# Reading x in eight transfers on two queues, and moving a one-hot comparison, at the start of a perceiver layer

### What does this kernel compute?

```python
x = x + xattn(layernorm(x), ctx, lens, ...)   # rmsnorm(.) @ W_in + b_in, plus scanned rows of ctx
x = x + attn(layernorm(x), w_qkv, ...)        # local attention, windows of 256, 16 heads
x = x + ffn(layernorm(x), Wg, W1, b1, W2, b2) # 8 experts, top 2, hidden size 1024

# xattn:
h = rmsnorm(embeds, g_res) @ W_in + b_in
h_patch = rmsnorm(patch_embeds, g_init)
bidx = cumsum(patch_lens, axis=1) - 1         # boundaries from the lengths
boundary_mask = zeros.at[bidx].set(1)
plug = clip(cumsum(boundary_mask, axis=1) - 1, 0, plen - 1)
return scan(h_patch)[plug] + h
```

### Which lines change?

x is read as eight transfers, one tile each, the even tiles on SP's queue and the odd ones on ScalarE's, each with a semaphore of its own. The lengths go first on ScalarE's queue. The rows b_in and g_init go to SP's queue between the two transfers of ctx; b_v, b_out, b_qk and w_gate go to the end of SP's first list. g_res stays on ScalarE's queue, behind x, with its own semaphore. oh_hi is compared after the first hnT_lo and no longer between the two square roots' VectorE steps.

```diff
-            lens_v = lens_in.rearrange("b (p j) -> p b j", p=P)
-            sp.dma_start(lens_i[:], lens_v).then_inc(lens_loaded, 16)
-            for b in range(B):
-                sp.dma_start(x_res[:, b * LT:(b + 1) * LT, :], x_rows[:, b * LT:(b + 1) * LT, :]).then_inc(x_loaded[b], 16)
+            for i in range(0, NT, 2):
+                sp.dma_start(x_res[:, i, :], x_rows[:, i, :]).then_inc(x_loaded[i], 16)
             sp.dma_start(w_in_sb[:], w_in.rearrange("(j p) d -> p j d", p=P)).then_inc(w_in_loaded, 16)
             for b in range(B):
                 sp.dma_start(ctx_sb[:, b * LT:(b + 1) * LT, :],
                              ctx_in[b, 0:L, :].rearrange("(k p) d -> p k d", p=P)).then_inc(ctx_loaded[b], 16)
+                if b == 0:
+                    sp.dma_start(b_in_row[:], b_in.partition_broadcast(P)).then_inc(rows_loaded, 16)
+                    sp.dma_start(g_init_row[:], g_init[0:D].partition_broadcast(P)).then_inc(rows_loaded, 16)
             sp.dma_start(w_out_sb[:], w_out.rearrange("(k p) n -> p k n", p=P)).then_inc(w_out_loaded, 16)
             for k in range(DC):
                 sp.dma_start(wq_raw[k][:], w_qkv[k * P:(k + 1) * P, :]).then_inc(wq_loaded[k], 16)
+            sp.dma_start(b_v_row[:], b_qkv[2 * D:3 * D].partition_broadcast(P)).then_inc(cols_loaded, 16)
+            sp.dma_start(b_out_row[:], b_out.partition_broadcast(P)).then_inc(cols_loaded, 16)
+            sp.dma_start(b_qk_col[:], b_qkv[0:2 * D].rearrange("(k p) -> p k", p=P),
+                         allow_slow_non_contiguous=True).then_inc(cols_loaded, 16)
+            sp.dma_start(w_gate_sb[:], w_gate.rearrange("(k p) e -> p k e", p=P)).then_inc(gate_loaded, 16)
...
         @block.scalar
         def _(act):
-            act.dma_start(b_in_row[:], b_in.partition_broadcast(P)).then_inc(rows_loaded, 16)
-            act.dma_start(g_init_row[:], g_init[0:D].partition_broadcast(P)).then_inc(rows_loaded, 16)
-            act.dma_start(g_res_col[:], g_res.rearrange("(k p) -> p k", p=P), allow_slow_non_contiguous=True).then_inc(rows_loaded, 16)
...
+            act.dma_start(lens_i[:], lens_in.rearrange("b (p j) -> p b j", p=P)).then_inc(lens_loaded, 16)
+            for i in range(1, NT, 2):
+                act.dma_start(x_res[:, i, :], x_rows[:, i, :]).then_inc(x_loaded[i], 16)
+            act.dma_start(g_res_col[:], g_res.rearrange("(k p) -> p k", p=P), allow_slow_non_contiguous=True).then_inc(g_res_loaded, 16)
             act.wait_ge(var_ready, 1)
             act.activation(sd[:], var_eps[:], ACT.Sqrt).then_inc(rooted, 1)
 
-            act.wait_ge(rows_loaded, 48)
+            act.wait_ge(g_res_loaded, 16)
...
             for i in range(NT):
-                if i % LT == 0:
-                    dve.wait_ge(x_loaded[i // LT], 16)
+                dve.wait_ge(x_loaded[i], 16)
                 own.step(dve.bn_stats(bn[:, i, :], x_res[:, i, :]))
...
-            dve.wait_ge(consts2, 6)
-            dve.tensor_tensor(oh_hi[:], cell_hi[:].unsqueeze(2).to_broadcast([P, B * NJ, 16]),
-                              iota16[:].unsqueeze(1).to_broadcast([P, B * NJ, 16]), ALU.is_equal).then_inc(onehots, 1)
             dve.wait_ge(rooted, 2)
             own.then(dve.reciprocal(tmp8[:], sd[:]))
...
+            dve.wait_ge(consts2, 6)
             for b in range(B):
                 keep_hnT_lo(b)
+                if b == 0:
+                    dve.tensor_tensor(oh_hi[:], cell_hi[:].unsqueeze(2).to_broadcast([P, B * NJ, 16]),
+                                      iota16[:].unsqueeze(1).to_broadcast([P, B * NJ, 16]), ALU.is_equal).then_inc(onehots, 1)
```

More of the change, by code:

```diff
@@ L280, in perceiver_layer @@
         sum_dram = nc.dram_tensor("sum_rows", (T + (LATE + 1) * P, D), F32, kind="Internal").ap()
-        x_loaded, h_used = [sem("x_loaded0"), sem("x_loaded1")], sem("h_used")
+        x_loaded, h_used = [sem(f"x_loaded{i}") for i in range(NT)], sem("h_used")
         lens_loaded, ctx_loaded = sem("lens_loaded"), [sem("ctx_loaded0"), sem("ctx_loaded1")]
-        w_in_loaded, rows_loaded = sem("w_in_loaded"), sem("rows_loaded")
+        w_in_loaded, rows_loaded, g_res_loaded = sem("w_in_loaded"), sem("rows_loaded"), sem("g_res_loaded")
         consts, consts2 = sem("consts"), sem("consts2")
@@ L514, in _ @@
             pool.iota(iota32[:], [[1, 32]], base=0, channel_multiplier=0, **exact).then_inc(consts2, 1)
-            pool.wait_ge(rows_loaded, 48)
+            pool.wait_ge(rows_loaded, 32)
             for n, i in enumerate(ORDER):
@@ L936, in _ @@
                                      ALU.mult).then_inc(scales_ready, 1)
-            dve.wait_ge(rows_loaded, 48)
+            dve.wait_ge(g_res_loaded, 16)
             for k in range(DC):
```

### What does the profiler show before the change?

One profiled execution on the slowest core, in us unless ns is written; L12 is line 12 of the kernel. 1 busy time (PEld: TensorE's weight loads), 2 busy tenths in 40 slices (PEclk: granted clock), 3 DMA queues, 4 the chain that ended last, 5 costly groups with the idle time before them and its releaser, 6 DMA issues.

```text
span 567.2 us, 10494 instructions
## 1 busy us (share of the span) xinstructions
PE 468.6 (83%) x3130; PEld 366.5 (65%) x3131; DVE 342.4 (60%) x516; ACT 210.2 (37%) x252; POOL 144.8 (26%) x164
## 2 busy tenths in 40 slices
PE   0786896999998999996179999999999999999500
PEld 0564654878775565885057888787888888877400
DVE  3939766684784777887856566664266655633110
ACT  0776552311115556433033555541155524412010
POOL 1438045000000222103120354322235442111232
PEclk9997988999999999996569999999999999999755
DMA  8950002100000000595167889889378986864476
GB/s 275 391 229 1 1 0 103 46 2 1 1 1 1 2 2 2 201 318 194 51 215 255 270 258 255 271 242 289 93 208 257 261 269 168 250 218 95 113 181 191
DMA packets 35737, 87.67 MB, mean 155 GB/s; under 512 B 5264, under 2 KB 5264, under 8 KB 35664
## 3 DMA queue, kind: packets, MB, share of 16 engines
q1 hardware_dynamic: 27616, 72.95, 37.7%
q0 software_dynamic: 5376, 12.06, 10.4%
q10 hardware_dynamic: 2704, 2.12, 1.4%
HBM read 74.54 MB, written 14.68 MB: 157 GB/s over the span
## 4 chain that ended last, share of the span: by engine, by line
PE 51%; DVE 19%; ACT 10%; DMA 8%; issue 6%; SPq 2%; PEldq 1%; ACTq 0%; POOLq 0%; DVEq 0%; POOL 0%
PE bank L1650 13%; PE head_banks L1676 13%; ACT probsT L777 5%; DVE neg_max L1070 4%; DMA w_raw<-in_L_ffn_W_dram 4%; DVE w_lo L1095 4%; PE head_banks L1477 3%; PE head_banks L1503 3%; PE bank L1463 3%; ACT w_hi L788 3%; PE bank L1452 3%; PE bank L1372 2%; PE head_banks L1695 2%; DMA x_res<-in_x_dram 2%; DMA x_rows<-x 1%
## 5 line engine op out<-in xcount | busy, mean ns | idle before, releaser
L1095 DVE TENSOR_TENSOR w_lo<-w_raw,w_hi 128x2048 f32 (+1 forms) x32 | 72.5, 2291 | 17.3 <-ACT w_hi L788 17.1
L1676 PE MATMUL head_banks<-w_hi,hT_hi 128*128 x152 | 62.1, 409 | 3.4 <-DVE hT_lo L1263 3.4
L1650 PE MATMUL bank<-w_hi,xT_hi 128*128 (+1 forms) x152 | 62.0, 408 | 3.3 <-issue 1.9
L788 ACT ACTIVATE w_hi<-w_raw 128x2048 f32 (+1 forms) x32 | 60.5, 1911 | 8.2 <-DMA w_raw<-in_L_ffn_W_dram 5.0
L1676 PE MATMUL head_banks<-w_hi,hT_lo 128*128 x152 | 60.4, 397 | 0.0
L1676 PE MATMUL head_banks<-w_lo,hT_hi 128*128 x152 | 60.3, 396 | 0.0
L1650 PE MATMUL bank<-w_lo,xT_hi 128*128 (+1 forms) x152 | 60.2, 396 | 0.0
L1070 DVE TENSOR_REDUCE neg_max<-head_banks 128x8 f32<-128x2048 f32 x16 | 36.7, 2292 | 19.5 <-PE head_banks L1477 19.5
L1650 PE MATMUL bank<-w_hi,xT_lo 128*128 (+1 forms) x152 | 47.7, 395 | 0.0
L1263 DVE SCALAR_TENSOR_TENSOR hT_lo<-head_banks,hT_hi 128x512 fp32r<-128x512 f32 x38 | 24.5, 686 | 33.4 <-ACT hT_hi L812 33.4
L829 ACT ACTIVATE y_sb<-y_sb,score_col 128x512 f32<-128x512 f32 x16 | 11.6, 724 | 88.1 <-DVE y_sb L1277 88.1
(11 more groups left out here) (275 smaller groups left out, 951.9 us busy)
## 6 DMA issues: line engine op xcount, KB each, us to landing
w_raw<-in_L_ffn_W_dram SPq DMA_DIRECT2D x34, 1024.0 KB, 6.0
b_row<-in_L_ffn_b_dram SPq DMA_DIRECT2D x23, 512.0 KB, 5.4
b_row<-in_L_ffn_b_dram SPq DMA_DIRECT2D x23, 256.0 KB, 4.8
ctx_sb<-in_ctx_dram SPq DMA_DIRECT2D x2, 2048.0 KB, 19.2
sum_rows<-x_res SPq DMA_DIRECT2D x16, 256.0 KB, 3.0
wq_raw<-in_L_attn_w_qkv_dram SPq DMA_DIRECT2D x4, 768.0 KB, 18.8
x_res<-in_x_dram SPq DMA_DIRECT2D x2, 1024.0 KB, 8.9
x_rows<-x SPq DMA_DIRECT2D x8, 256.0 KB, 3.7
```

Of the source, the lines that this page charges most:

```text
L788: act.activation(w_hi[:, bass.ds(base + q * QCOLS, QCOLS)], w_raw[:, q % 2, :], ACT.Copy).then_inc(hi_split, 1)
L1095: dve.tensor_tensor(w_lo[:, bass.ds(base + q * QCOLS, QCOLS)], w_raw[:, q % 2, :], w_hi[:, bass.ds(base + q * QCOLS, QCOLS)].bitcast(F32), ...
L1650: last = pe.matmul(banks[a], x_part[:, k, :], w[:, bass.ds(s + k * H + a * 512, 512)], start=(k == 0 and x_part is xT_hi and w is w_hi), s ...
L1676: last = pe.matmul(banks[4], h_part[:, k, :], w[:, bass.ds(s + DC * H + k * D, D)], start=(k == 0 and h_part is hT_hi and w is w_hi), stop ...
```

### What were the times without the change?

| | before |
|---|---|
| device time, median of 3 runs | 572.26 us (568.84 to 574.75) |
| time of the profiled execution | 569.26 us |
| its span | 567.2 us |
| TensorE matmul busy | 468.6 us (83%) |
| VectorE busy | 342.4 us (60%) |
| ScalarE busy | 210.2 us (37%) |
| GpSimd busy | 144.8 us (26%) |
| HBM read, written | 74.54 MB, 14.68 MB |

### Did it help?

The kernel needs nearly the same time, 0.37% less.

The changed kernel took 567.73 us (median of 22 runs, 565.54 to 569.91), the kernel before 569.62 us beside it (22 runs, 567.0 to 574.75). The ratio is 0.9963, 95% interval 0.9947 to 0.9979: 569.62 x 0.0037 = 2.1 us faster. (The 572.26 us of the kernel before is the median of its first three runs; all 22 have 569.62.)

The account below looks back on a forecast made before the run. The prediction took the chain of the first 25 us, from x landing to the first embedding products, as setting all later stages: 572.3 - 2.5 = 569.8 us, 8 times in 10 between 566.3 and 572.8.

Parts of the forecast that it names:

- 1.5 + 0.9 = 2.4: First normalised row: w_in about 1.5 us earlier plus ScalarE's idle 0.89 us removed; row at about 17.9, not 20.31.
- The range and the likeliest outcome: Whole kernel: 8 times in 10 between 566.3 and 572.8 us; within 1% of the time before, chance 0.85.
- Statistics 3 us earlier: Start: single rows of x released as they land, without rows beside them; the statistics end at about 11.5, not 14.5.
- W_in 1.5 us earlier: Start: half a megabyte now coming later brings w_in, which TensorE began to turn at 15.03, forward by about 1.5 us.
- the freed root: Second square root: its reciprocal no longer waits for oh_hi on VectorE, which removes ScalarE's idle 0.89 us for row factors.
- The one-hot move frees 1.8 us: Second root's reciprocal about 1.8 us earlier; oh_hi and a 2.36 us comparison hidden behind the first embedding's 4.67 us.
- Carried to the end nearly whole: Later stages hang in order on the first 25 us, so a saving there should reach the end nearly whole.
- The strongest way to the other side: Start: w_in shares engines with the second queue's x rows, neither lands sooner; oh_hi delays hit products 2.29 us: 573.5 us.

Follow-up runs that it names:

- both shorter chains: Changed kernel with GpSimd's first additions held until the oh_lo comparisons are done, and the blocks ahead of the third embedding: 0.9927 of the kernel before.

### Why was the prediction right, and where its steps were not?

The forecast was 2.5 us less, 0.4%; measured were 2.1 us, 0.37% (interval 0.21 to 0.53%). (The sum takes 2.5 us where its working gives 1.5 + 0.9 = 2.4.) Timed once more beside other kernels it was 0.11%, with an interval from 0.41% faster to 0.18% slower. The range and the likeliest outcome, within 1%, held. The forecast's 569.8 us stands 2.1 us above the measured 567.73 because it starts from 572.3, the median of three runs of the kernel before; the median of 22 is 569.62.

The main cause of the gain is when the loads land: with the loads changed and the comparison left in its old place the kernel took 0.9967 of the time before (interval 0.9947 to 0.9986), and with the comparison moved alone 0.9996 (0.9975 to 1.0017). Of the loads the move of the bias and scale rows does the most: alone, in its one profile, it brought the first hit products (the products of the two one-hot tensors) 2.0 us forward, the whole change 2.6, though its time, 0.9991 (0.996 to 1.0022), isn't told from the kernel before. That the total came out so near is in part luck: the loads gave more than forecast at the first normalised row and the comparison's move nothing.

**Statistics 3 us earlier.** Right: they ended at 11.42 us, forecast 11.5, before 14.47. Released tile by tile, VectorE waited 1.33 us in two gaps and had one tile left when the last came.

**W_in 1.5 us earlier, because half a megabyte of rows leaves its way.** Right in direction, too small: it was turned from 12.41 in place of 15.03, 2.6 us; with x split and the rows still on ScalarE's queue, from 13.96. But there was a second reason to move the rows, which the prediction missed. With x split and the rows left on ScalarE's queue behind it, the kernel was slower by 1%: ScalarE issued transfers until 21.5 us, one of them for 9.89 us, while its first square root was ready to run at 12.2.

**The row factors would then wait for w_in's turning, and the freed root takes away ScalarE's idle 0.89 us.** Not quite: the g_res column, now queued behind x, landed last, and ScalarE stood 2.33 us for it. So the first split of w_in came only 1.4 us earlier (14.88 against 16.25) for all of w_in's 2.6. But all four splits were over 2.0 us earlier (17.40 against 19.43), and the wait of 0.89 us was gone: the first normalised row came at 17.27, forecast 17.9, before 20.31. That wait would have gone without the freed root too: with the comparison put back ScalarE didn't wait for the row factors either, and the row came at 17.64. Putting the column ahead of x took the wait for it away and made x's last tile 1.7 us later: no gain.

**The one-hot move frees 1.8 us, and what it adds back is hidden behind the first embedding.** This is the step that failed. It set oh_hi and an oh_lo of 2.36 us, 4.65 us together, against an embedding of 4.67 us. With the move alone the reciprocal did come 1.76 us earlier and the first embedding 0.86, and all of it was gone at the hit products (28.36 against 28.40 us), which need oh_hi, oh_lo and TensorE. Oh_lo, now right behind oh_hi, took 3.37 us and ended at 28.30; TensorE's embedding, with more of its products at 0.63 us, took 5.22 us and ended at 28.16. In the changed kernel it was the same: oh_lo took 3.37 us in both profiles, and the hit products started at 25.78, when an embedding of 5.46 us ended as well, and at 25.32 after a wait of 0.78 us for oh_lo. The length of oh_lo is the work of GpSimd's additions of b_in to x: with those held back until the comparisons were done, it took 2.28 us, TensorE didn't wait for it, and the hit products started 1.0 us earlier from the same start. With the comparison back in its old place and the new loads they started at 25.80. The move is worth nothing here that these times could show.

**Carried to the end nearly whole.** As an average it was, but not as a mechanism. In one profile 3.0 us at the first normalised row became 2.6 at the hit products, 2.5 at the fifth embedding and 1.0 at the attention; in a second 4.0 became 3.1, 3.1 and 4.5. The first profile lost 1.5 us in the fifth embedding, at the lower clock (granted 0.50); the second ran it at the higher one, 2.99 us. TensorE had stood idle just before it for 1.56 and 1.57 us, and for 1.56 in the kernel before, where it ran at the higher one too; so why the clock fell in the first profile stays open. Where the chain was shortened further and TensorE stood idle there for 2.45 us, in three profiles, the embedding took 5.46 us. From the experts' first products to the end the profiles of this study took from 277 to 283 us with the same code there (before 278.5), so a lead of 2 us is seen only over many runs.

**The strongest way to the other side** was that w_in lands no sooner and oh_hi delays the hit products by its 2.29 us, 573.5 us; those terms give 572.3 + 2.29 = 574.6 us. Its first half didn't happen. Its second half did: with the move alone what oh_hi, a longer oh_lo and a longer embedding added cost just what the move had freed.

### What carries over to other kernels?

Before an instruction is moved off a wait, look for the next place that needs its result: here a comparison moved out of the wait between the two square roots cost in front of the next products what it had freed, in part because another engine's additions lengthened the comparison behind it. An engine that computes should issue few transfers ahead of its first computation: here a single issue held ScalarE for 9.89 us. In a chain in which TensorE stands idle between stages, a shorter wait can be given back to the clock in the next stage, so a lead must be followed through several stages and executions before it is counted.

### What did the runs show of the hardware that was not expected?

- The issue of w_gate (16 KB, rows of 32 bytes) held its engine for 4.30 us in the kernel before, 9.89 us on ScalarE's queue behind x, and 11.89 us at the end of SP's list, where nothing waited for it.
- A VectorE comparison of 128x2048 with two SBUF inputs took 2.28 us alone and 3.37 us beside GpSimd's additions, which took 3.33 us in place of 1.27. Of two comparisons in a row the first kept 2.28 to 2.39 us and the second took 3.37; a comparison that began 1.0 us before an addition under way ended took 3.18, one that began 0.2 us before 2.36.
- In the kernel before the granted clock stood at 1.00 from 24 to 26 us while products of 128x512 took 0.63 us each, as they do where it is 0.50; in the changed kernel the same products stood beside 0.50. In the first stage the durations are to be read, not that row.
- Filling idle stretches with 47 transposes raised the mean granted clock of the whole execution from a median of 0.925 (kernel before, 35 runs) to 0.936 (12 runs, together with both shorter chains), with no overlap; the two shorter chains alone had a median of 0.927.
